# Two-layer transformer step on one core: gate step in three parts, other places for normalisation and ranks, an earlier first load, dense passes last in one filling round

### Which function is being tuned?

```python
x = L0_attn_x
xn = _layernorm(x)
x = x + _L0_attn_ref(xn, ...) + _L0_ffn_ref(xn, ...)
xn = _layernorm(x)
x = x + _L1_attn_ref(xn, ...) + _L1_ffn_ref(xn, ...)

def _L0_ffn_ref(x, ...):                       # dense branch
    h = _silu(tlin(x, w1, s1)) * tlin(x, w2, s2)
    h = _gelu(tlin(h, h1, h1s))
    h = _gelu(tlin(h, h2, h2s))                # "h2" in the kernel
    return tlin(h, w3, w3s)                    # "w3" in the kernel

def _L1_attn_ref(x, ...):                      # gated linear attention, per head
    gk = log_sigmoid(x @ gk_w1 @ gk_w2 + gk_b2) / 16
    b = cumsum(gk within a chunk)
    qg, kg = q * exp(b) * scale, k * exp(-b)
    o = qg @ H + (qg @ kg.T * causal) @ v      # H carries the state between chunks
    return (o / rms(o) * g_norm_w * silu(x @ Wg)) @ Wo

def _L1_ffn_ref(src, ...):
    attn = softmax(q @ k.T * 8**-0.5) @ v @ Wo + bo      # 16 heads
    x = layer_norm(src + attn)
    expert = floor(x @ router_w + router_b) mod 4
    y = relu(x @ W1[expert] + b1[expert]) @ W2[expert] + b2[expert]
    return layer_norm(x + y)
```

### Which lines change?

In the list of steps, the gate step of A1 becomes three: the subtraction that gives the log-sigmoid goes from pair 4 to pair 3, the four scans stay at pair 4, and the subtraction of the chunk's middle goes to pair 5. The scaling half of A0's normalisation goes from pair 14 to 15. The rank products go behind the last output transpose of pair 30, which also exchanges their PSUM bank with that of the transpose. The residual sum of the dense branch goes from pair 31 to 30. In round -2 all F steps but one load come behind all others. The first dense input and the dense weights are asked for in the constants block, behind its own loads, and no longer at the start of the attention block.

```diff
@@ attention_order
     put(4, "C2", "aoT", HPG - 1)
-    put(4, "A1", "gz2")
+    put(3, "A1", "gz2")
+    put(4, "A1", "cum")
+    put(5, "A1", "mid")
     put(4, "B2", "m_st", 1)
...
-    put(30, "C2", "rank")
     put(31, "C2", "slot")
     put(9, "C2", "r1_ld")
     put(14, "A1", "A", 0)
-    put(14, "A0", "front2")
+    put(15, "A0", "front2")
     put(15, "A1", "A", 2)
...
     put(29, "A1", "oT", 0)
     put(30, "A1", "oT", 1)
+    put(30, "C2", "rank")
     put(31, "A1", "gwo")
...
-    put(31, "F", "x1")
+    put(30, "F", "x1")
@@ attention: live
-            return [step for step in order
-                    if (every and step[2] % every == 0 if step[0] == "idle" else 0 <= r + OUT_OF[step[0]] < BATCH)]
+            steps = [step for step in order
+                     if (every and step[2] % every == 0 if step[0] == "idle" else 0 <= r + OUT_OF[step[0]] < BATCH)]
+            return sorted(steps, key=lambda step: step[0] == "F" and step[1] != "x1p_ld") if r == -2 else steps
@@ attention: sync
-            def dense_weights():
-                for c in range(HID):
-                    at = slice(HID * c * P, (HID * c + HID) * P)
-                    for part, dst in enumerate((f_hi, f_lo)):
-                        sp.dma_start(dst[:, at].bitcast(F32), d_f[:, part, at]).then_inc(f_loaded[c], 16)
...
                 if isinstance(base, int) and add == -3:
-                    dense_weights()
                     rest_of_weights()
...
                     if kind == "g1_ld":
+                        if isinstance(base, int) and add + OUT_OF[stage] == 0:
+                            continue
                         last = uses["F"].index(f"h2{HID - 1}") + 1
@@ attention: vector
                         nc.vector.tensor_tensor(logsig[:, :], logsig[:, :], z_log[:, :], ALU.subtract).then_inc(S["logsig"], 1)
+                    elif kind == "cum":
                         dve.wait_ge(S["logsig"], upto(stage, 1, 1))
                         dve.wait_ge(S["e_ready"], upto(stage, 1, 0))
                         for t in range(TILES):
                             ins = nc.vector.tensor_tensor_scan(cum[:, t, :], ones_row[:, :], logsig[:, t * P:(t + 1) * P], 0.0,
                                                                ALU.mult, ALU.add)
                         ins.then_inc(S["cum"], 1)
+                    elif kind == "mid":
                         dve.wait_ge(S["cum"], upto(stage, 1, 1))
@@ layer1: constants block, sync
                 for dst, src in ((f_w3[:, :], HANDED["plain"][:, A_W3 * P:]), (w3_row[:, :], HANDED["rows"][:, 2, :]),
                                  (f_scale[:, :], HANDED["cols"][:, A_AT["h2s"]:A_AT["h2s"] + HID])):
                     sp.dma_start(dst, src).then_inc(w3_in, 16)
+                for part, dst in enumerate((g1_hi, g1_lo)):
+                    sp.dma_start(dst[:, :, :].bitcast(F32), d_g1[part, 0]).then_inc(g1_in, 16)
+                for c in range(HID):
+                    at = slice(HID * c * P, (HID * c + HID) * P)
+                    for part, dst in enumerate((f_hi, f_lo)):
+                        sp.dma_start(dst[:, at].bitcast(F32), d_f[:, part, at]).then_inc(f_loaded[c], 16)
                 sp.wait_ge(ins_done, 6 * 16)
                 sp.wait_ge(w3_in, 48)
```

More of the change, by code:

```diff
@@ L877, in attention @@
               f_hi, f_lo, f_w3, f_scale, expert_id, place, place0, token0, plan, plan_i, d_x1, d_g1, d_full, d_stack, d_xnb, d_r1, d_sorted,
-              f_loaded, b_loaded, d_f, d_b, d_cols):
+              f_loaded, b_loaded, g1_hi, g1_lo, g1_in, d_b, d_cols):
     with ExitStack() as ctx:
@@ L895, in attention @@
         x1 = sb("x1", [P, TILES, P])
-        g1_hi = sb("g1_hi", [P, HID, SEQ], F32R)
-        g1_lo = sb("g1_lo", [P, HID, SEQ], F32R)
         h2g = sb("h2g", [P, HID, SEQ])
@@ L984, in bank @@
             return psum[:, bank_of[u], :]
-        sems("g1_in", "x1p_in", "x1_out", "xnb_out", "xnb_in", "x1r_in", "r1_out", "qk_st", "b_in0", "b_in1", "c_in0", "c_in1", "m_in0", "m_in1",
+        S["g1_in"] = g1_in
+        sems("x1p_in", "x1_out", "xnb_out", "xnb_in", "x1r_in", "r1_out", "qk_st", "b_in0", "b_in1", "c_in0", "c_in1", "m_in0", "m_in1",
              "ones_in", "r1_back", "sorted")
@@ L2077, in layer1 @@
         f_scale = c2.enter_context(nc.sbuf_tensor("b_f_scale", [P, HID], F32))
+        g1_hi = c2.enter_context(nc.sbuf_tensor("b_g1_hi", [P, HID, SEQ], F32R))
+        g1_lo = c2.enter_context(nc.sbuf_tensor("b_g1_lo", [P, HID, SEQ], F32R))
+        g1_in = ctx.enter_context(nc.semaphore("b_g1_in"))
         def col(name, i=0):
@@ L2151, in layer1 @@
                   f_hi, f_lo, f_w3, f_scale, expert_id, place, place0, token0, plan, plan_i, d_x1, d_g1, d_full, d_stack, d_xnb, d_r1, d_sorted,
-                  f_loaded, b_loaded, d_f, d_b, d_cols)
+                  f_loaded, b_loaded, g1_hi, g1_lo, g1_in, d_b, d_cols)
         c2.close()
```

### What does the profiler show before the change?

One profiled execution on the slowest core, in us unless ns is written; L12 is line 12 of the kernel. 1 busy time (PEld: TensorE's weight loads), 2 busy tenths in 40 slices (PEclk: granted clock), 3 DMA queues, 4 the chain that ended last, 5 costly groups with the idle time before them and its releaser, 6 DMA issues. The chain is left out here.

```text
span 2641.7 us, 44858 instructions
## 1 busy us (share of the span) xinstructions
PE 2391.2 (91%) x14462; PEld 1655.3 (63%) x14462; DVE 1925.0 (73%) x3701; ACT 1340.5 (51%) x1927; POOL 586.4 (22%) x630
## 2 busy tenths in 40 slices
PE   7999999999999857899999999999999999998596
PEld 6788888888888635555555555555555555553395
DVE  6888888888888514667777777787777777762375
ACT  4444444444444312456566656666665656556242
POOL 1111211121111100111322122222312131212276
PEclk9999999999999877899999999999999999997798
DMA  6445224322341143433343333423343333311473
GB/s 188 145 141 138 78 78 131 98 81 78 93 127 52 40 150 88 124 89 90 107 129 110 101 91 117 139 88 90 102 140 93 97 107 92 81 37 33 146 236 102
DMA packets 195549, 280.29 MB, mean 106 GB/s; under 512 B 21672, under 2 KB 151161, under 8 KB 186880
## 3 DMA queue, kind: packets, MB, share of 16 engines
q1 hardware_dynamic: 189952, 266.47, 34.3%
q0 software_dynamic: 5504, 12.63, 1.3%
HBM read 148.65 MB, written 131.91 MB: 106 GB/s over the span
## 5 line engine op out<-in xcount | busy, mean ns | idle before, releaser
L1600 DVE TENSOR_REDUCE c_row_max<-b_psum 128x2 f32<-128x1024 f32 x512 | 624.0, 1219 | 267.5 <-PE b_psum L1303 265.6
L1446 ACT ACTIVATE c_prob<-b_psum 128x1024 f32<-128x1024 f32 x512 | 524.5, 1025 | 336.9 <-PE b_psum L1326 331.3
L1303 PE MATMUL b_psum<-c_bk,c_bq 24*128 24x512 f32 x1024 | 261.2, 509 | 61.2 <-DVE c_row_max L1600 51.0
L1336 PE MATMUL b_psum<-c_prob,c_v_aug 128*32 128x512 f32 x2048 | 285.4, 631 | 5.8 <-ACT c_ao_sb L1454 5.6
L1326 PE MATMUL b_psum<-c_cq,c_ck 25*128 25x512 f32 x1024 | 261.9, 514 | 28.2 <-ACT c_prob L1446 25.0
L1326 PEld LDWEIGHTS b_psum<-c_cq,c_ck 25*128 25x128 f32 x1024 | 97.0, 188 | 210.4 <-ACT c_prob L1446 114.5
L335 PE MATMUL a_psum<-a_yT_hi,a_w_hi 128*128 128x512 f32 x512 | 206.9, 404 | 8.9 <-issue 5.9
L335 PE MATMUL a_psum<-a_yT_hi,a_w_lo 128*128 128x512 f32 x512 | 203.5, 397 | 0.0
L335 PE MATMUL a_psum<-a_yT_lo,a_w_hi 128*128 128x512 f32 x512 | 203.5, 397 | 0.0
L461 ACT ACTIVATE a_g<-a_psum,a_cols 128x512 f32<-128x512 f32 x64 | 44.1, 689 | 237.7 <-PE a_psum L335 234.0
L1303 PEld LDWEIGHTS b_psum<-c_bk,c_bq 24*128 24x128 f32 x1024 | 96.7, 186 | 107.9 <-DVE c_row_max L1600 85.4
(11 more groups left out here) (300 smaller groups left out, 5358.6 us busy)
## 6 DMA issues: line engine op xcount, KB each, us to landing
sorted_scratch<-a_pad SPq DMA_DIRECT2D x16, 2184.5 KB, 14.8
g_scratch<-a_g_hi SPq DMA_DIRECT2D x16, 1024.0 KB, 4.0
g_scratch<-a_g_lo SPq DMA_DIRECT2D x16, 1024.0 KB, 7.1
c_g_hi<-g_scratch SPq DMA_DIRECT2D x16, 1024.0 KB, 6.1
c_g_lo<-g_scratch SPq DMA_DIRECT2D x16, 1024.0 KB, 8.2
stack_scratch<-c_qk_hi SPq DMA_DIRECT2D x256, 64.0 KB, 1.6
d_wt<-expert_scratch SPq DMA_DIRECT2D x19, 834.0 KB, 5.8
c_bq<-stack_scratch SPq DMA_DIRECT2D x128, 96.0 KB
```

The lines of the kernel that those rows point to most:

```text
L1303: mm = nc.tensor.matmul(psum[:, max_bank(i, alone) + x, :], bq[r, j, cut(t)], bk[r, j, :], start=True, stop=True)
L1336: mm = nc.tensor.matmul(psum[32 * g:32 * g + 32, PV, :], v_aug[:, kb, HPG * j + g, :], prob[:, (2 * i + g // 2) % 4, g % 2, :], start=(kb ...
L1446: nc.scalar.activation(prob[:, i % 4, :, :], psum[:, at:at + 2, :], ACT.Exp, scale=DH1 ** -0.5).then_inc(S["exp"], 1)
L1600: nc.vector.tensor_reduce(row_max[:, t, at:at + 3:2], psum[:, bank0:bank0 + 2, :], AX.X, ALU.max).then_inc(S["row_max"], 1)
```

### How long did it take before?

| | before |
|---|---|
| median of 3 runs | 2638.96 us (2634.1 to 2640.53) |
| profiled execution: own time, span | 2643.48 us, 2641.7 us |
| TensorE (matmul) busy | 2391.2 us, 91% |
| VectorE busy | 1925.0 us, 73% |
| ScalarE busy | 1340.5 us, 51% |
| GpSimd busy | 586.4 us, 22% |
| mean granted TensorE clock | 0.950 |

### What did the forecast say?

TensorE was taken to set the pace from 940 to 2480 us. Gains of 24 us (steady rounds), 5 (early load) and 4 (filling round) sum to 33 us, giving 2606 us, range 2592 to 2625 in 8 cases of 10.

### Did it help?

New time over old: 0.9743, so faster.

The changed kernel takes 2572.23 us (median of 10, 2563.38 to 2579.18), the kernel before 2636.75 us (10 runs, 2628.08 to 2657.77). These two medians lie 64.5 us apart. The ratio over the runs is 0.9743 with a 95% interval of 0.9715 to 0.9772, which is 68 us less, between 60 and 75. I had predicted 2606 us, range 2592 to 2625: the direction was right, the gain twice the size that I had counted.

A forecast was written before the change was run, and what follows sets the result against it.

The forecast's parts named there:

- the waits behind the gate step and the ranks would go: Steady rounds, TensorE: waits of 1.25 us behind the gate step and 0.69 us for the expert places should vanish.
- part of it would come back, so 24 us of 40: Steady rounds: 2.5 us a round, 40 us over 16 rounds, cut to 24 us for returning waits on the exponentials.
- The loss that I feared most: Steady rounds: VectorE late elsewhere and ScalarE's logarithm delaying the gate step return the time, ending at 2642 us; slower 0.03.
- moving the normalisation gives nothing: Steady rounds: the 0.91 us wait only passes to the next maximum, as VectorE stays full there; no gain counted.
- The early load, 5 us: At the start: dense weights and first input asked for some 5 us earlier, shortening the 11.1 us wait by that much.
- The new order of the filling round, 4 us: Filling round: earlier query and key stores attack waits of 9.2 and 4.3 us; TensorE standing during normalisation leaves 4 of 13.5.

### Why the prediction had the direction right and the size wrong

**The main cause.** In the steady rounds TensorE no longer waits for VectorE behind the gate step, at the output product and at the second row maximum: a round at full clock takes 81.5 us instead of 84.6. Over the 15 rounds between the first and the last output product that is 15 x 3.1 = 46 us, where I had counted 24. The filling brings the first output product 24 us nearer to the end of layer 0 (169.7 to 145.4 us in the two profiles), where I had counted 9. Together 70 us, inside the measured 60 to 75.

Timed one by one, the parts give less: 23 us for the gate step, 10 for the ranks and the residual sum, 12 for the filling, 45 in all. What the record shows beside that is the granted clock of each run: 0.953 on average over 25 runs of the kernel before, 0.951 to 0.954 over 10 runs with each part alone, 0.961 over 12 runs of the changed kernel. At the same clock of 0.960 five runs of the changed kernel took 2567.7 to 2579.2 us and the only run of the kernel before 2630.95 us, some 57 us more than their mean. So I estimate that some 10 of the 68 us come with the higher clock, which the parts did not raise singly; in the two profiles 12 us of such gain lie in the filling (6.9 and 5.1 us, below). No run shows why only the whole change raised it.

**That the waits behind the gate step and the ranks would go: right.** With the gate step alone in three parts a round at full clock took 83.1 us (1.5 less) and the kernel 23 us less; with only the ranks and the residual sum moved, 83.3 us (1.3 less) and 10 us less (2 to 19). Putting the normalisation back into its old place in the changed kernel costs 0.2 us a round. The three parts make 1.5 + 1.3 + 0.2 = 3.0 of the 3.1 us: in a round at full clock they add up, because each frees a wait at another point of the round.

**That part of it would come back, so 24 us of 40: wrong.** This step made the number too small. I listed 2.5 us of waits a round and then took off two fifths, for waits on the exponentials that should grow. They did not, and the steady rounds gave 46 us: the waits on the exponentials were 1.8 us in a round at full clock before, 1.6 us after. ScalarE had room (54 us busy in a round of 84), and VectorE, 65 us busy in a round, had gaps in the pairs that got the moved work. Ahead of the row maximum of pair 4, where the subtraction of some 0.7 us has gone, it stood idle for 1.85 us in the kernel before (timeline of VectorE):

```profile
1540.54 1.23 DVE L1600 TENSOR_REDUCE c_row_max<-b_psum 128x2 f32<-128x1024 f32 x1 [1.85 <-PE b_psum L1303]
```

With the scans alone at pair 4 the row-maximum product behind them started without a wait. The discount was a habit, not read from rows; such gaps of VectorE left nothing to take it for. The loss that I feared most, VectorE late at other maxima, did not come either: in 1000 us the waits for row maxima fell from 41.7 to 16.0 us.

**That moving the normalisation gives nothing: nearly right at full clock, wrong on the clock.** The wait of 0.91 us became one of 0.40 us at the next maximum, as VectorE stays full there: 0.2 us a round. But behind the long wait the granted clock sometimes fell. In the kernel before, a stretch around such a fall (windows view: stretch, busy times, then the granted clock):

```profile
1485.95:1487.95 2.00, 1.18 (x5) 0.85 (x6) 2.00 (x4) 1.03 (x1) 1.06 (x1) 0.97 0.00 0
1487.95:1489.95 2.00, 2.00 (x7) 1.52 (x7) 1.09 (x1) 0.33 (x1) 0.00 (x0) 0.50 0.82 229
1489.95:1491.95 2.00, 2.00 (x15) 0.58 (x13) 0.70 (x1) 1.59 (x3) 0.00 (x0) 0.67 0.72 186
```

TensorE had stood for 0.90 us until 1486.77 us; about a microsecond later its clock was at 0.50, the level of 1.2 GHz, and at 1.00 (2.4 GHz) again within some 4 us. In ten steady rounds of each profile there were 8 such falls before and 4 after, each worth some 1.0 to 1.5 us. Of the 8, two lay about 20 us into the round, behind the wait at the gate step, five 46 to 47 us into it, behind the wait at the normalisation, and one 77 us into it, behind a wait of some 0.7 us that the change does not touch. All 4 after lay behind this last wait. No profile with the gate step in three parts has a fall about 20 us into a steady round, and with the normalisation put back two falls came back behind its wait. So a wait that goes takes its own falls of the clock with it, for which I had no term. Fewer waits did not always mean fewer falls, though: with the gate step alone in three parts there were 17 in ten rounds, all behind the waits that were left, and profiles of kernels with the old steady rounds had from 8 to 15.

**The early load, 5 us: right in size.** I had expected it to shorten the first wait of TensorE for the dense weights by 5 us; that wait fell from 11.1 to 7.3 us. With nothing else changed than the early load, the first residual sum of the dense branch came 3.7 us sooner after the end of layer 0 (47.0 us instead of 50.7); in the changed kernel 6.0 us. Four profiles with the early load have 44.7 to 47.9 us here, four without it 50.6 to 51.0.

**The new order of the filling round, 4 us: wrong, 13 us.** I set the two waits for data that go, 9.2 and 4.3 us, against the wait for the normalisation that comes, which measured 4.8 us, and left the clock out. From the first residual sum to the transposes of the gated keys the kernel before took 69.3 us and the changed one 56.0; with only the early load it stayed at 69.7. All profiles with the old order have 65.3 to 69.8 us here, the three with the new one 56.0 to 56.9. Of the 13.2 us, 2.1 come before the first row maximum, 4.3 are the vanished wait for the next dense input, and 6.9 are the same products at a higher clock: 1.7 between the first row maximum and the dense product, and 5.2 behind it (24.70 us at a granted clock of 0.76, 19.47 at 1.00). Before, TensorE had stood for 9.2 us and, fourteen products later, for 4.3 us, and the granted clock was 0.69 from the end of the first of these waits to the end of the second, and 0.76 behind it; after, the dense passes keep it busy until the data are there. When dummy products filled the second gap of the kernel before, the stretch behind it ran in 19.4 us at clock 1.00 too, although the dummies themselves cost what they gained.

The Trainium skill, page "TensorE: Matmul & The Clock Gate", section "HAM oscillation — how this bites in real kernels", tells of a matmul kernel in which TensorE goes back to half clock in each wait for data and pays for it in the work behind the wait. The trace agrees for the waits of 9.2 and 4.3 us.

**The rest.** The remaining 5.1 us of the filling, between the gated keys and the first output product (49.7 to 44.6 us), are the clock again: TensorE was busy for 42.62 us before and 37.52 after with the same 239 products, at a granted clock of 0.85 and 0.96, and idle for 7.1 us both times. With the filling changes alone that stretch took 48.4 us, with the gate step alone in three parts 46.5, so most of it comes with the steady changes.

### What carries over to other kernels?

Where one engine sets the pace and its waits are short and lie at different points of a round, list the waits with their place, and discount the gain of moving a piece of work only if the engine that does it has no gap at the new place. In a filling phase ask which engine will stand, and what its clock will be when it starts again: work that can wait belongs behind the stores that others wait for, where it also keeps the matrix engine running.

### What did the runs show of the hardware that I had not expected?

The granted clock of TensorE fell behind waits as short as 0.67, 0.90 and 1.26 us in an otherwise busy round, to 0.50 for some microseconds, in some rounds and not in others with the same instructions; a round with one such fall was 82.57 us instead of 81.5. The kernel with the old steady rounds and the new filling shows it behind the gate step, where TensorE waited 1.26 us until 1267.06 us:

```profile
1266.00:1268.00 2.00, 0.94 (x4) 0.65 (x5) 1.41 (x2) 0.98 (x2) 0.00 (x0) 1.00 0.13 35
1268.00:1270.00 2.00, 2.00 (x6) 1.46 (x6) 0.82 (x1) 0.00 (x0) 0.00 (x0) 0.51 0.03 8
1270.00:1272.00 2.00, 2.00 (x16) 0.90 (x15) 0.35 (x1) 0.98 (x2) 0.00 (x0) 0.64 0.00 0
```

What decides whether a given wait is followed by a fall these runs leave open.

The Trainium skill, page "TensorE: Matmul & The Clock Gate", section "A second HAM failure mode: psum-queue depth-cycling", tells of a kernel in which TensorE stands only briefly between groups of products and its clock still swings between the two levels. The trace agrees, with 8 falls in ten rounds before and 4 after.
